# Attention's opening reordered: the first transposes move between products of weights, two groups' statistics move forward on VectorE, and ones are written as 32-bit words

### What is the reference?

```python
def attention(x, W_dq, W_uq, W_dkv, W_uk, W_uv, W_o):     # 16 heads of 16, latents of 128
    k_eff = (W_dq.T @ W_uq.T @ W_uk).reshape(nh, hs, n_kvl)
    v_eff = jnp.transpose((W_uv.T @ W_o.T).reshape(n_kvl, nh, hs), (1, 0, 2))
    c_kv = x @ W_dkv.T
    q = (x @ W_dq.T @ W_uq.T).reshape(B, T, nh, hs)
    q_lat = jnp.einsum('bqhd,hdl->bhql', q, k_eff)
    attn = jnp.einsum('bhql,bkl->bhqk', q_lat, c_kv) / sqrt(hs)      # causal, softmax
    y_lat = jnp.einsum('bhqk,bkl->bhql', softmax(causal(attn)), c_kv)
    return jnp.einsum('bhql,hld->bqhd', y_lat, v_eff).reshape(B, T, C)

x = x + attention(layernorm(x), ...)
x = x + gated_ffn(layernorm(x), ...)       # a recurrence of 64 steps' form, as one reference function
x = x + gated_deltanet(layernorm(x), ...)  # a chunked recurrence
x = x + gated_ffn(layernorm(x), ...)
```

### Which lines change?

It does three things. The order of the prologue's first items is changed: both transposes of group 0 come between const 0 and const 1, and const 2 comes behind the second latent products. The statistics of groups 3 and 4 on DVE leave the items `norm 3` and `norm 4` and stand as items of their own behind the first group's `qk` items; the normalising on POOL stays where it was. The rows of ones in the three stacks of k (3 partitions of 4096 bf16 each) are written as 2048 words of 32 bits, each holding two bf16 ones.

```diff
+TWO_ONES = 1 + 0x3F80 / 2 ** 23
...
+    STATS_AHEAD = (3, 4)
...
         more = project(2) + [("norm", 4)] + project(3)
         first, second = project(0), project(1)
-        self.prologue = [("norm", 0), ("norm", 1), ("const", 0), ("const", 1), ("const", 2)] + first[:4] + second[:2]
-        self.prologue += first[4:6] + second[2:4] + [("norm", 2)] + first[6:] + second[4:] + [("norm", 3)]
+        self.prologue = [("norm", 0), ("norm", 1), ("const", 0)] + first[:2] + [("const", 1)] + first[2:4] + second[:2]
+        self.prologue += first[4:6] + second[2:4] + [("norm", 2), ("const", 2)] + first[6:8]
+        self.prologue += [("stats", g) for g in self.STATS_AHEAD] + first[8:] + second[4:] + [("norm", 3)]
...
-                if item[0] != "norm":
+                if item[0] not in ("norm", "stats"):
                     b = ring[at % len(ring)]
...
-            if kind == "norm":
+            if kind in ("norm", "stats"):
                 return
...
-            if kind == "norm":
+            if kind == "stats" or kind == "norm" and a[0] not in self.STATS_AHEAD:
                 self.ln.vector(e, unmet, *a)
...
                 for st in range(STACKS):
-                    e.memset(self.kst[st][self.ROWS:self.ROWS + self.MAX_ROWS, :, :], 1.0).then_inc(*s["k_ones"].did(st))
+                    e.memset(self.kst[st][self.ROWS:self.ROWS + self.MAX_ROWS, :, :].bitcast(F32), TWO_ONES).then_inc(*s["k_ones"].did(st))
```

### Where does the old version spend its time?

How to read it: one execution, slowest core, us unless ns; L and a number is a source line. 1 busy time by engine, 2 the same in 40 slices (tenths; PEclk the granted TensorE clock), 3 DMA queues, 4 the chain that set the end, 5 groups by cost and what they waited for, 6 DMA issues and landing times.

```text
span 1284.0 us, 32364 instructions
## 1 busy us (share of the span) xinstructions
PE 1166.2 (91%) x13250; PEld 717.1 (56%) x13250; DVE 857.1 (67%) x2072; ACT 662.6 (52%) x1449; POOL 391.0 (30%) x614
## 2 busy tenths in 40 slices
PE   6889999999999999998799997768899778899995
PEld 3334444444434444433688885436676666688884
DVE  6686868777788888871563367797867563465255
ACT  4446666676666666666432237745554222342232
POOL 5421414141300000002333125645564223643210
PEclk9899999999999999999899998989999999999998
DMA  6754425454564444400000000102111110000003
GB/s 205 165 138 51 88 30 95 59 90 61 90 121 51 51 51 51 51 3 2 1 1 1 1 26 15 31 9 57 38 37 32 40 30 12 3 1 1 1 9 123
DMA packets 78755, 61.65 MB, mean 48 GB/s; under 512 B 41360, under 2 KB 65552, under 8 KB 78480
## 3 DMA queue, kind: packets, MB, share of 16 engines
q1 hardware_dynamic: 77456, 57.18, 24.8%
q10 hardware_dynamic: 1152, 2.41, 0.6%
HBM read 38.20 MB, written 20.97 MB: 46 GB/s over the span
## 4 chain that ended last, share of the span: by engine, by line
PE 32%; DVE 10%; issue 5%; POOL 3%; ACT 1%; DMA 0%; POOLq 0%; DVEq 0%; SPq 0%
PE psum L1044 8%; PE psum L1050 7%; PE psum L1059 2%; PE psum L1588 2%; PE psum L1528 2%; DVE d_products L1725 2%; DVE d_inverse L1730 2%; PE psum L1566 2%; DVE d_conv_sum L1800 1%; PE psum L1557 1%; PE psum L1523 1%; PE psum L1510 1%; PE psum L1514 1%; PE psum L257 1%; PE psum L1537 1%
## 5 line engine op out<-in xcount | busy, mean ns | idle before, releaser
L751 ACT ACTIVATE weights<-psum 128x512 f32<-128x512 f32 (+1 forms) x608 | 318.3, 584 | 156.9 <-PE psum L652 154.8
L652 PE MATMUL psum<-q_stack,k_stack 99*128 99x512 bf16 (+3 forms) x768 | 224.0, 328 | 1.8 <-ACT weights L751 1.0
L574 PE MATMUL psum<-k_stack,q_stack 96*128 96x512 bf16 (+3 forms) x768 | 209.2, 328 | 5.3 <-DVE maxima L809 2.0
L809 DVE TENSOR_REDUCE maxima<-psum 128x1 f32<-128x512 f32 (+2 forms) x304 | 189.2, 683 | 12.5 <-PE psum L574 11.9
L806 DVE CUSTOM_DVE_ANT_0 unread<-psum,mask_scores 128x384 bf16<-128x384 f32 (+1 forms) x256 | 159.5, 623 | 50.3 <-PE psum L574 26.8
L669 PE MATMUL psum<-weights,v_rows 128*17 128x512 f32 (+3 forms) x1536 | 162.0, 494 | 0.1
L545 POOL TENSOR_TENSOR residual<-residual,att_o 128x256 f32<-128x256 f32 x32 | 23.3, 727 | 350.0 <-DVE att_o L842 350.0
L1044 PE MATMUL psum<-f_xT,f_weights_hi 128*128 128x512 f32 x384 | 122.9, 402 | 4.2 <-DVE f_hidden L1160 2.1
L652 PEld LDWEIGHTS psum<-q_stack,k_stack 99*128 99x128 bf16 x768 | 72.6, 98 | 90.1 <-ACT weights L751 41.3
L1086 ACT ACTIVATE f_gates<-psum,ffn_biases 128x512 f32<-128x512 f32 x72 | 49.5, 689 | 140.4 <-PE psum L1050 132.6
L1128 DVE TENSOR_TENSOR f_state<-f_gates 128x512 f32<-128x512 f32 x32 | 27.2, 849 | 116.5 <-POOL f_gates L1003 73.8
(11 more groups left out here) (168 smaller groups left out, 2238.8 us busy)
## 6 DMA issues: line engine op xcount, KB each, us to landing
qk_parts<-a_parts SPq DMA_DIRECT2D x32, 384.0 KB, 3.6
q_stack<-qk_parts SPq DMA_DIRECT2D x90, 128.0 KB, 6.6
k_stack<-qk_parts SPq DMA_DIRECT2D x90, 128.0 KB, 7.3
residual<-in_x SPq DMA_DIRECT2D x8, 512.0 KB, 7.4
out_x<-residual SPq DMA_DIRECT2D x8, 512.0 KB, 3.0
ffn_weights<-in_ffn_w ACTq DMA_DIRECT2D x1, 2048.0 KB, 11.7
systems<-d_attnT_k_kb_v SPq DMA_DIRECT2D x32, 64.0 KB, 1.8
d_systems<-systems SPq DMA_DIRECT2D x4, 512.0 KB, 3.5
```

The lines of the kernel that those rows point to most:

```text
L574: m = e.matmul(out[:, i * width:(i + 1) * width], self.qst[st][0:self.ROWS, h, qb * P:(qb + 1) * P], self.kst[st][0:self.ROWS, h, k0:k0 + ...
L652: m = e.matmul(out[:, j * width:(j + 1) * width], self.kst[st][0:self.ROWS + self.MAX_ROWS, h, kb * P:(kb + 1) * P], self.qst[st][0:self.R ...
L751: e.activation(self.weights[n % 2][:, heads[0]:heads[-1] + 1, 0:width], bank[self.score_bank[n, i]][:, 0:len(heads) * width].rearrange("p ...
L809: e.tensor_reduce(to, scores.rearrange("p (h x) -> p h x", h=len(heads)), AXIS_X, ALU.max, negate=True).then_inc(*s["max_red"].did(u, w_at))
```

### How fast was the old version?

| | |
|---|---|
| median of 3 runs | 1285.15 us |
| profiled execution, its own time | 1286.14 us |
| its span in the trace | 1284.0 us |
| PE busy | 1166.2 us (91%) |
| DVE busy | 857.1 us (67%) |
| ACT busy | 662.6 us (52%) |
| POOL busy | 391.0 us (30%) |
| mean granted clock of PE | 0.969 |

### Faster or slower?

Run time stayed within half a per cent, down by 0.48%.

The changed kernel takes 1279.98 us (median of 8 runs, 1276.22 to 1282.71), the kernel before 1284.81 us (8 runs, 1282.14 to 1289.94): 4.83 us less. The ratio is 0.9952, with a 95% interval of 0.9931 to 0.9973. The profiled execution has a span of 1277.7 us at a mean granted clock of 0.975 (before: 1284.0 us and 0.969).

A forecast was written before the change was run, and what follows sets the result against it. The opening was taken to be bound by a chain from normalised group 0 through latents, q and k, and HBM to the stack loads. Gains of 2.8 + 1.5 + 0.2 = 4.5 us gave 1280.6 us, range 1276.5 to 1284.2.

The forecast's parts named there:

- the front: Prologue chain from normalised group 0 to the stack loads: latents begin near 13.1 us, everything behind 2.8 us earlier.
- the clock: Stretches of low granted clock: more gain possible if they shrink with PE's waits; no size counted in the sum.
- The front needs both of its halves: Prologue: earlier latents gain only if DVE, kept to 22.4 us by memsets, takes the first remainder earlier; together about 2.8 us.
- The memsets: Three memsets of ones on DVE: about 2.1 us each instead of 4.27, giving back 6.4 us; DVE free about 16.5.
- Group 4's statistics: Statistics on DVE where PE waits 1.83 us for DVE: moved forward, that wait mostly goes, worth about 1.5 us.
- Group 3's statistics: Statistics on DVE, followed by idle DVE time behind slow latent products: moving them forward counted as 0.2 us.

### Why was the prediction right, and which of its terms were off?

The prediction was a fall of 4.5 us to 1280.6 us (1276.5 to 1284.2) and 0.73 for a change within 0.5%. Measured: 1279.98 us, 4.83 us less, a ratio of 0.9952 with an interval of 0.9931 to 0.9973. The total was right, and the fall, 0.48%, lies just inside the 0.5% (0.47% in a second set of runs). Two of its terms were off, the front too large by 1.0 us and the clock put at nothing where 1.3 us came, and they nearly cancelled; that the total came so close is in part luck.

**The main cause.** The gain has two parts of unlike kind, and both are made in the first 80 us. The larger is the statistics of groups 3 and 4, taken by VectorE while it had nothing else to do: with these alone the kernel took 1282.37 us against 1285.77 before, and the softmax began 2.82 us earlier (82.07 instead of 84.89 us, in an earlier execution of the same kernel). More than half of that is a wait of TensorE for VectorE that fell from 1.83 to 0.26 us, the rest a stretch of low clock that had followed the wait. The smaller is a chain at the very front that is shortened only by the new order and the 32-bit memsets together: TensorE's first mask product came at 35.58 instead of 37.41 us. With both parts the softmax begins 5.3 us earlier, and what follows is nearly a plain shift. The parts also show when every trace is counted from its own first product of weights, whose load does not always land at the same time: the 21st exponential of the softmax came at 91.49 us before, at 88.72 and 88.85 in two executions with the statistics alone, and at 86.28 and 86.44 in two of the whole change.

**The front needs both of its halves: right.** The prediction said that the earlier latents are worth nothing while the memsets keep VectorE to 22.4 us. With the order alone the latents began at 13.50 us instead of 15.89, but the first remainder at 22.58 us, right behind the last memset, and the mask product at 37.63 us. With the words alone VectorE waited 6.58 us, and the mask product was at 37.98 us. With both, and the statistics left where they were, it was at 35.88 us. This rests on the traces. The times of the three kernels (0.9985, 0.9988 and 0.9981 of before, each with an interval that reaches 1) do not tell them apart.

**The memsets: right.** Forecast were about 2.1 us each instead of 4.27; the starts of two in a row are at 11.43 and 13.57 us, 2.14 us apart. The prediction put VectorE free at about 16.5 us, but its own 22.4 less 6.4 is 16.0, and 15.92 was measured; nothing hung on the slip. The Trainium skill, in "VectorE: DVE Perf Modes", section "Zero memsets can be issued as uint32 (trn2)", says that a memset takes one cycle for each element whatever its type; the trace agrees (3.47 us busy for 4096 bf16, 1.76 us for 2048 f32), and shows it for a value other than zero.

**The front's size: the term of 2.8 us was too large; it measured 1.83 us between the first two traces.** The prediction took the latents to begin at 13.1 us and then to run as before. They began at 13.35 us, 2.54 us earlier, and the second began only 1.96 us earlier (15.75 against 17.71), because the first took 2.40 us instead of 1.82. The last 0.13 us went between there and the mask product.

TensorE's first float32 work runs at about half pace, whatever it is: the first products of weights take 1.22 us, and eight transposes just behind them 1.97 us, against 1.04 us later on. Before, products of weights filled most of that time; the new order puts the transposes and the first latents into it. The case for this is a run with six idle products on TensorE from 1.44 us on: the same work then took 0.71 and 1.09 us, the first latent 1.82 us, and the mask product came at 34.67 us. In a second execution of the changed kernel the slow pace ended before the latents, the first took 1.82 us, and the mask product came 25.52 us behind the first product of weights, against 26.11 in the first execution and 27.84 before. So part of what the front loses hangs on where the slow pace ends. Counted like that, the three executions with both halves of the front have the mask product at 25.5 to 26.1 us and the five without at 27.8 to 28.4, a gain of 1.7 to 2.8 us.

The slow durations are those of the lower of the two clock levels: one matmul of a latent product took up to 1.22 us there and 0.59 us later, and up to 1.22 us also from 64 us on in the trace where the granted clock reads 0.50. Yet the granted clock in the profile reads 1.00 from 10 us on. The Trainium skill, "TensorE: Matmul & The Clock Gate", section "What's actually happening", gives 1.2 GHz for an array that has been idle and 2.4 GHz for a busy one; the durations agree. Its section "Seeing it yourself" warns that the recorded clock events are not always to be relied on, which fits the 1.00 beside doubled durations.

**Group 4's statistics, 1.5 us: right.** TensorE's wait for VectorE behind them went from 1.83 to 0.26 us, 1.57 us, in each of the five executions with the statistics moved forward, and stayed 1.83 us in all four without.

**Group 3's statistics, 0.2 us: too small to be seen.** With the statistics alone the first latent of group 2 began at 44.63 instead of 44.86 us, 0.23 us earlier, but the second at 48.93 instead of 48.89, and the products at 60.7 us stood where they had stood (60.69 and 60.66). VectorE had room for both groups in their new place: with the whole change they were done when the next remainder began at 30.66 us, off the chain, since SyncE was busy issuing stack loads until 32.6 us.

**What the sum lacked: the clock, about 1.3 us.** The prediction said only in words that more would come if the stretches of low clock shrank. The first latents of group 3 took 3.29 us before and 1.99 us after. From 65 to 75 us the granted clock was 0.74 or 0.83 in the four kernels where TensorE had just waited 1.83 us for VectorE, and 1.00 in the five executions without that wait. The time at which that product comes does not decide it: with the order and the memsets changed and the statistics in their old place the product behind the wait came at 63.89 us and the clock was low, and with the statistics alone it came at 64.28 us, without the wait, and the clock stayed at 1.00. So it is the place of the statistics that decides this stretch. The wait alone does not explain it, though. In all nine executions TensorE waits 1.80 us for VectorE once more, 10 to 13 us further on, and in none does the clock fall in the 5 us behind that wait. The changed kernel there:

```profile
71.79 0.27 PE L585 MATMUL psum<-identity,negmax 128*32 128x128 f32 x1 [1.80 <-DVE negmax L817]
```

```profile
68.00:70.00 2.00, 1.99 (x12) 0.98 (x10) 1.89 (x5) 1.30 (x3) 0.00 (x0) 1.00 0.11 39
70.00:72.00 2.00, 0.21 (x2) 0.24 (x3) 1.82 (x6) 0.37 (x1) 1.15 (x1) 1.00 0.00 0
72.00:74.00 2.00, 2.00 (x9) 0.93 (x8) 1.96 (x5) 1.04 (x2) 0.00 (x0) 1.00 0.57 197
```

The kernel before, ahead of the wait that the low clock followed:

```profile
60.00:62.00 2.00, 1.53 (x6) 0.45 (x6) 2.00 (x5) 0.63 (x2) 1.15 (x1) 1.00 1.09 124
62.00:64.00 2.00, 1.77 (x11) 0.95 (x10) 2.00 (x5) 0.85 (x2) 0.00 (x0) 1.00 1.08 126
```

In the kernel before, TensorE had been busy 3.30 of the 4 us ahead of the wait that the low clock followed; in the changed kernel it had been busy throughout ahead of the wait that none followed. Whether that is the reason, no run tests.

The stretch from about 40 us was shorter too in the changed kernel (a clock of 0.84 and 0.99 instead of 0.66 and 0.83 from 35 to 45 and from 45 to 55 us); this one differs between executions of the same kernel (0.62 and 0.87 in the second execution of the change) and is no sure part of the gain.

**The sum after the fact,** between the first two traces: 1.83 (front) + 0.60 (between the mask product and group 3's transposes, where the stretch from 40 us was shorter) + 1.57 (group 4's statistics) + 1.31 (clock behind the wait) = 5.3 us, as the softmax begins. The medians fell by 4.83 and 5.24 us in the two sets of runs.

### What carries over to other kernels?

When two engines both arrive late at the same point, shortening one of them shows nothing: look at which comes last after the first repair, and price the two changes as one. Work that an engine does in the middle of a stretch where another waits for it can be moved to where the first is idle, and it may give back more than its own length: here 1.57 us of waiting went, and with it 1.3 us of low clock behind the wait. Not every such wait has that cost (an equal one further on had none), so look at the durations behind each. When starts differ by half a microsecond from execution to execution, count times from the first product of each trace before comparing effects of 1 to 2 us. When the first products of a kernel are reordered, price whatever comes first at the pace that the trace shows for first work, not at its later duration.

### What did the runs show of the hardware that was not expected?

TensorE's first float32 work was at half pace although the record of the granted clock says 1.00: eight transposes took 1.97 us there and 1.04 us a little later, and 1.09 us in the same place when idle products of zeros ran from 1.44 us on. The slow pace did not end at one time: in one execution of the changed kernel the product of weights at 13.35 us already took 0.66 us instead of 1.06, and with the new order alone the first latents, from 13.50 to 16.48 us, took 2.98 us instead of 1.82.

Behind the same wait of 1.83 us the clock's low stretch was not of one length: with the order and the memsets changed and the statistics left in place the clock stayed at 0.50 from 64 to 70 us, in the kernel before for about half as long. Low stretches also came where most executions had none, from 84 to 90 us in that same execution and from 78 to 82 us in the one with idle products. The first of these traces had its softmax 1.9 us later than the kernel before, counted at the 21st exponential, while the median of ten runs of that kernel was 2.3 us under the kernel before. One trace is thus no measure of an effect of that size.
